# Retention and feed-forward of a four-stage transformer kernel: two programs made one, with scores issued one chunk ahead and feed-forward weight work on GpSimd

## What was changed

Retention and feed-forward become one program. Within the loop the scores of chunk c+1 and the projection of chunk c+2 are issued ahead of the output of chunk c, and the state has two buffers. The norm works on pairs of row tiles, with a transpose bank for each pair, and its steps are placed within the loops. Four LoRA products stand ahead of the first projection, the other four within the loop; ScalarE copies them out of PSUM and GpSimd adds them to the dequantised weights and makes the low parts. The attention's operand preparation comes behind that work on GpSimd. VectorE keeps the key and query gain products. The high and low parts of the up weights share a buffer with the attention's second weight set, and the clearing of the experts' rows is queued behind the loads. The diff, cut to its core:

```diff
+class PairNorm:
+
+
+    def __init__(self, nc, ctx, tag, x_tok, xT_h, xT_l, ident, banks, spent):
+        sb = lambda n, s: ctx.enter_context(nc.sbuf_tensor(f"{tag}_{n}", s, F32))
+        sem = lambda n: spent.append(ctx.enter_context(nc.semaphore(f"{tag}_{n}"))) or spent[-1]
+        self.stats, self.mv = sb("stats", [P, NT, 6]), sb("mv", [P, NT, 2])
+        self.var, self.power, self.rstd = sb("var", [P, NT]), sb("power", [P, NT]), sb("rstd", [P, NT])
+        self.x, self.xT_h, self.xT_l, self.ident, self.banks = x_tok, xT_h, xT_l, ident, banks
+        self.s_stats, self.s_mv, self.s_rstd = sem("stats_done"), sem("mv_done"), sem("rstd_done")
+        self.s_x, self.s_tr, self.s_hi, self.s_lo = sem("x_done"), sem("tr_done"), sem("hi_done"), sem("lo_done")
+
+    def dve_moments(self, dve, t):
+
+        dve.bn_stats(self.stats[:, t, :], self.x[:, t, :]).then_inc(self.s_stats, 1)
+        dve.wait_ge(self.s_stats, t + 1)
+        dve.bn_aggr(self.mv[:, t, :], self.stats[:, t, :]).then_inc(self.s_mv, 1)
+
+    def pool_power(self, pool):
+        pool.memset(self.power[:], -0.5).then_inc(self.s_rstd, 1)
+
+    def pool_rstd(self, pool, p):
+        cols = slice(2 * p, 2 * p + 2)
+        pool.wait_ge(self.s_mv, 2 * p + 2)
+        pool.tensor_scalar(self.var[:, cols], self.mv[:, cols, 1], LN_EPS, None, ALU.add).then_inc(self.s_rstd, 1)
+        pool.wait_ge(self.s_rstd, 2 * p + 2)
+        pool.tensor_tensor(self.rstd[:, cols], self.var[:, cols], self.power[:, cols], ALU.pow).then_inc(self.s_rstd, 1)
+
+    def dve_scale(self, dve, t):
+
+        dve.wait_ge(self.s_rstd, 2 * (t // 2) + 3)
+        dve.tensor_scalar(self.x[:, t, :], self.x[:, t, :], self.mv[:, t, 0:1], self.rstd[:, t:t + 1],
+                          ALU.subtract, ALU.mult).then_inc(self.s_x, 1)
+
+    def bank(self, p):
+        return self.banks[p].rearrange("p (k q) -> p k q", k=KD)
+
+    def tensor(self, pe, p):
+        pe.wait_ge(self.s_x, 2 * p + 2)
+        for j in range(2):
+            for k in range(KD):
+                last = pe.transpose(self.bank(p)[:, k, j * P:(j + 1) * P], self.x[:, 2 * p + j, k * P:(k + 1) * P],
+                                    self.ident)
+        last.then_inc(self.s_tr, 1)
+
+    def scalar_hi(self, act, p):
+        act.wait_ge(self.s_tr, p + 1)
+        act.activation(self.xT_h[:, :, 2 * p * P:(2 * p + 2) * P], self.bank(p), ACT.Copy).then_inc(self.s_hi, 1)
+
+    def dve_lo(self, dve, p):
+        cols = slice(2 * p * P, (2 * p + 2) * P)
+        dve.wait_ge(self.s_hi, p + 1)
+        dve.tensor_tensor(self.xT_l[:, :, cols], self.bank(p), self.xT_h[:, :, cols].bitcast(F32), ALU.subtract)\
+           .then_inc(self.s_lo, 1)
...
+    EARLY = 4
...
+    def load_lora(self, act, d):
+        for j, name in enumerate(("up", "down")):
+            act.dma_start(self.lora_a[j][:], d[f"f_{name}_a"]).then_inc(self.lora_loaded, 16)
+            act.dma_start(self.lora_b[j][:], d[f"f_{name}_b"]).then_inc(self.lora_loaded, 16)
...
-def retention_stage(nc, ps, x_tok, xT_h, xT_l, ident, ffn, operands, spent, d):
+def first_stages(nc, ps, x_tok, xT_h, xT_l, ident, ffn, operands, results, spent, d):
...
+        EARLY = ffn.EARLY
+        LATE = {3 + n - EARLY: n for n in range(EARLY, 8)}
+        ROWS_Q = HALF // P
...
+            pe.wait_ge(ffn.lora_loaded, 16 * 4)
+            for n in range(EARLY):
+                ffn.lora(pe, ps[:, 2 + n, :], n)
             pe.wait_ge(wqk_lo, 1)
...
             for c in range(NT):
-                pe.wait_ge(kg_done, c + 1)
                 pe.wait_ge(kv_done, 2 * c + 2)
-                if c >= 1:
-                    pe.wait_ge(fresh_done, c)
-                for g in range(2):
-                    last = pe.matmul(ps[:, 7, g * P:(g + 1) * P], kg[:, c % 2, g * P:(g + 1) * P],
-                                     kv[:, c % 2, D + g * P:D + (g + 1) * P], start=True, stop=True)
-                last.then_inc(state_mm, 1)
+                if c in LATE:
+                    ffn.lora(pe, ps[:, c % 2, :], LATE[c])
+                if c + 1 < NT:
+                    pe.wait_ge(kg_done, c + 1)
+                    if c >= 1:
+                        pe.wait_ge(fresh_done, c)
+                    for g in range(2):
+                        last = pe.matmul(ps[:, 7, g * P:(g + 1) * P], kg[:, c % 2, g * P:(g + 1) * P],
+                                         kv[:, c % 2, D + g * P:D + (g + 1) * P], start=True, stop=True)
+                    last.then_inc(state_mm, 1)
                 pe.wait_ge(qg_done, c + 1)
                 pe.wait_ge(state_done, c + 1)
-                pe.wait_ge(aT_done, c + 1)
                 if c >= 1:
                     pe.wait_ge(out_done, c)
                 for g in range(2):
-                    pe.matmul(ps[:, 6, g * P:(g + 1) * P], qgT[:, c % 2, g, :], state[:, g, :],
+                    pe.matmul(ps[:, 6, g * P:(g + 1) * P], qgT[:, c % 2, g, :], state[:, c % 2, g, :],
                               start=(g == 0), stop=False, skip_group_check=True)
+                if c + 1 < NT:
+                    scores(c + 1)
+                if c + 2 < NT:
+                    project(c + 2)
+                if c + 2 == NT:
+                    pe.wait_ge(kv_done, 2 * NT)
+                    pe.wait_ge(ffn.lora_done, 8)
+                    rnorm.tensor(pe, 0)
+                    rnorm.tensor(pe, 1)
+                pe.wait_ge(aT_done, c + 1)
                 for h in range(RH):
                     last = pe.matmul(ps[:, 6, h * RD:(h + 1) * RD], aT[:, c % 2, h % 4, h // 4, :],
                                      kv[:, c % 2, D + h * RD:D + (h + 1) * RD], start=False,
                                      stop=(h == RH - 1), skip_group_check=True)
                 last.then_inc(out_mm, 1)
-                if c + 1 < NT:
-                    scores(c + 1)
-                if c + 2 < NT:
-                    project(c + 2)
-
-            pe.wait_ge(ffn.loaded, 16 * ffn.N_LOADS)
-            pe.wait_ge(aT_done, NT)
-            for n in range(6):
-                ffn.lora(pe, ps, n)
-            pe.wait_ge(out_done, NT)
-            norm.tensor(pe)
+
+            pe.wait_ge(fresh_done, NT - 1)
+            rnorm.tensor(pe, 2)
+            pe.wait_ge(w_lo, 4)
+            for th in range(NHALF):
+                pe.wait_ge(rnorm.s_lo, 2 * th + 2)
+                for f in range(FT):
+                    n = th * FT + f
+                    if n >= 2:
...
+                    if n == 2:
+                        pe.wait_ge(out_done, NT)
+                        rnorm.tensor(pe, 3)
+                if th == 1:
+                    fnorm.tensor(pe, 0)
+                    fnorm.tensor(pe, 1)
+                pe.wait_ge(w_lo, 8)
...
+            def lora_copy(n, bank):
+                act.wait_ge(ffn.lora_mm, n + 1)
+                if n >= EARLY:
+                    act.wait_ge(w_full, n - EARLY + 1)
+                act.activation(ffn.lora_w[:, n % EARLY, :], bank, ACT.Copy).then_inc(ffn.lora_done, 1)
+
+            def weights_hi(n):
+                act.wait_ge(w_full, n + 1)
+                act.activation(piece(n, w_h), piece(n, w), ACT.Copy).then_inc(w_hi, 1)
+
+            for n in range(EARLY):
+                lora_copy(n, ps[:, 2 + n, :])
...
-            norm.scalar_hi(act)
+            for c in range(1, NT - 1):
+                if c in LATE:
+                    lora_copy(LATE[c], ps[:, c % 2, :])
+                if c - 1 < 4:
+                    weights_hi(c - 1)
+            for p in range(3):
+                rnorm.scalar_hi(act, p)
+            act.wait_ge(up_mm, 1)
+            for n in range(NHALF * FT):
+                act.wait_ge(relu_done, n + 1)
+                if n >= FT:
+                    act.wait_ge(down_mm, ROWS_Q)
+                act.activation(hid_h[:, n % FT, :], hid[:, n % 2, :], ACT.Copy).then_inc(hid_hi, 1)
+                if n < 4:
+                    weights_hi(4 + n)
+                if n == 3:
+                    rnorm.scalar_hi(act, 3)
+            for p in range(4):
+                fnorm.scalar_hi(act, p)
 
         @block.gpsimd
         def _(pool):
             pool.memset(state[:], 0.0).then_inc(state_zero, 1)
+            rnorm.pool_power(pool)
+            fnorm.pool_power(pool)
             pool.wait_ge(loaded, 16 * N_LOADS)
+
+            def weights_full(n):
+                pool.wait_ge(ffn.w_scaled, n + 1)
+                pool.wait_ge(ffn.lora_done, n + 1)
+                pool.tensor_tensor(piece(n, w), ffn.lora_w[:, n % EARLY, :], piece(n, w), ALU.add).then_inc(w_full, 1)
+
+            def weights_low(n):
+                pool.wait_ge(w_hi, n + 1)
+                pool.tensor_tensor(piece(n, w_l), piece(n, w), piece(n, w_h).bitcast(F32), ALU.subtract)\
+                    .then_inc(w_lo, 1)
+
+            for c in range(NT):
+                if c in (2, 4, 6):
+                    rnorm.pool_rstd(pool, c // 2 - 1)
+                if c >= 1:
+                    weights_full(c - 1)
```

(203 more changed lines are left out.)

90 lines of the change are left out of this document (4 added, 86 removed).

## The program it belongs to

```python
def _L0_attn_ref(x, Wq, bq, Wk, bk, Wv, bv):      # retention, 8 heads
    ...
    def step(Sstate, qkv):
        attn = jnp.einsum('bhid,bhjd->bhij', qi, ki) * D
        inner = jnp.einsum('bhij,bhjd->bhid', attn, vi)
        cross = jnp.einsum('bhid,bhde->bhie', qi * cross_scale[:, :, None], Sstate)
        S_new = chunk_decay[:, None, None] * Sstate + jnp.einsum('bhjd,bhje->bhde', ki * kv_scale[:, :, None], vi)
        return (S_new, inner + cross)

def _L0_ffn_ref(x1, ...):
    w_up = dequant4bit(w_up_q, w_up_scale).T
    y1 = x1 @ w_up + b_up + x1 @ w_up_lora_a @ w_up_lora_b
    x2 = jax.nn.relu(y1)
    w_down = dequant4bit(w_down_q, w_down_scale).T
    return x2 @ w_down + b_down + x2 @ w_down_lora_a @ w_down_lora_b

x = _layernorm(x + _L0_attn_ref(x, ...))
x = _layernorm(x + _L0_ffn_ref(x, ...))
x = _layernorm(x + _L1_attn_ref(x, ...))
x = _layernorm(x + _L1_ffn_ref(x, ...))
```

## Where the time went without the edit

| | before |
|---|---|
| median of 3 runs | 1166.74 us (1164.79 to 1167.05) |
| profiled execution | 1168.29 us, span 1166.3 us |
| mean granted TensorE clock | 0.939 of full |
| TensorE matmuls busy | 1049.8 us (90%) |
| VectorE busy | 788.7 us (68%) |
| ScalarE busy | 608.4 us (52%) |
| GpSimd busy | 577.3 us (50%) |

### Profiler output for the unedited kernel

How to read it: one execution, slowest core, us unless ns; L and a number is a source line. 1 busy time by engine, 2 the same in 40 slices (tenths; PEclk the granted TensorE clock), 3 DMA queues, 4 the chain that set the end, 5 groups by cost and what they waited for, 6 DMA issues and landing times. The chain is left out here.

```text
span 1166.3 us, 23016 instructions
## 1 busy us (share of the span) xinstructions
PE 1049.8 (90%) x6380; PEld 914.3 (78%) x6380; DVE 788.7 (68%) x1851; ACT 608.4 (52%) x1777; POOL 577.3 (50%) x638
## 2 busy tenths in 40 slices
PE   6888976999999999899999989999999998679990
PEld 4765875888888888788888878888888887569980
DVE  2866755776767777576777657677776775455676
ACT  3003223665666666566666656666656664136541
POOL 0520015555567466556756655665656453145076
PEclk9875987999999999999999999999999999569995
DMA  9505310102002011200201220020010101189982
GB/s 284 143 1 178 107 55 1 28 20 73 20 19 57 27 20 32 63 20 19 62 22 20 45 50 20 19 64 19 20 28 20 28 20 28 47 297 401 403 279 85
DMA packets 55338, 91.71 MB, mean 79 GB/s; under 512 B 15104, under 2 KB 33536, under 8 KB 54048
## 3 DMA queue, kind: packets, MB, share of 16 engines
q1 hardware_dynamic: 41904, 72.40, 20.8%
q10 hardware_dynamic: 10224, 9.31, 2.3%
q0 software_dynamic: 3072, 8.39, 2.2%
HBM read 79.59 MB, written 18.74 MB: 84 GB/s over the span
## 5 line engine op out<-in xcount | busy, mean ns | idle before, releaser
L945 ACT ACTIVATE a_probs<-ps,a_nbias 128x128 f32<-128x128 f32 (+7 forms) x256 | 192.8, 753 | 156.2 <-DVE a_nbias L1059 154.9
L1059 DVE CUSTOM_DVE_ANT_0 ps<-ps,a_mask,a_nqrs 128x128 f32<-128x128 f32 (+7 forms) x256 | 206.8, 822 | 62.4 <-issue 38.0
L1071 DVE TENSOR_TENSOR a_pT_l<-ps,a_pT_h 128x512 fp32r<-128x512 f32 x288 | 185.2, 685 | 92.5 <-ACT a_pT_h L955 92.4
L817 POOL TENSOR_TENSOR a_qsum<-a_qrot 128x512 f32<-128x512 f32 x64 | 82.1, 1283 | 233.9 <-DVE a_qrot L709 233.9
L955 ACT ACTIVATE a_pT_h<-ps 128x512 fp32r<-128x512 f32 x288 | 159.8, 620 | 11.2 <-PE ps L1216 10.4
L1216 PE MATMUL ps<-ident,a_probs 128*128 128x128 f32 x1152 | 154.9, 274 | 4.7 <-DVE a_pT_l L1071 3.7
L55 PE MATMUL ps<-a_kT_h,a_qT_h 128*128 128x512 f32 (+3 forms) x384 | 132.8, 346 | 14.1 <-issue 4.7
L1216 PEld LDWEIGHTS ps<-ident,a_probs 128*128 128x128 f32 x1152 | 130.2, 140 | 18.0 <-DVE a_pT_l L1071 7.9
L56 PE MATMUL ps<-a_kT_l,a_qT_h 128*128 128x512 f32 (+3 forms) x384 | 133.6, 348 | 0.0
L57 PE MATMUL ps<-a_kT_h,a_qT_l 128*128 128x512 f32 (+3 forms) x384 | 133.3, 347 | 0.0
L55 PE MATMUL ps<-a_pT_h,a_v_h 128*128 128x512 f32 x288 | 126.2, 438 | 0.0
(11 more groups left out here) (266 smaller groups left out, 2480.4 us busy)
## 6 DMA issues: line engine op xcount, KB each, us to landing
m_w<-in_m_w SPq DMA_DIRECT2D x63, 384.0 KB, 14.8
a_recip<-recip_rows SPq DMA_DIRECT2D x64, 256.0 KB, 3.7
a_wset<-in_a_wset SPq DMA_DIRECT2D x8, 1024.0 KB, 6.0
y_rows<-in_c_zero SPq DMA_DIRECT2D x1, 8064.0 KB, 27.6
y_rows<-m_yb ACTq DMA_DIRECT2D x63, 128.0 KB
r_xT<-in_xT SPq DMA_DIRECT2D x1, 1024.0 KB, 5.7
x_tok<-in_x SPq DMA_DIRECT2D x1, 1024.0 KB, 9.5
f_quant<-in_f_up_q SPq DMA_DIRECT2D x1, 1024.0 KB, 12.0
```

Of the source, the lines that this page charges most:

```text
L817: pool.tensor_tensor(qsum[:], qrot[:, 0, :], qrot[:, 1, :], ALU.add).then_inc(q_sum, 1)
L945: act.activation(probs[:, s % 2, h, 0:L], score_bank(s, h), ACT.Exp, scale=-1.0, bias=nbias[:, s % 2, h:h + 1], accum_out=total[:, s % 2, ...
L1059: dve.tensor_tensor_reduce(out=score_bank(s, hh), in0=score_bank(s, hh), in1=mask[:, S - L:S], scale=nqrs[:, s % 2, hh:hh + 1], scalar=-MA ...
L1071: dve.tensor_tensor(pT_l[:, u % FBUF, :], turn_bank(("p", s, kt)), pT_h[:, u % FBUF, :].bitcast(F32), ALU.subtract).then_inc(pT_lo, 1)
```

## A guess before measuring

Up to the attention, 166 us in, engines were taken to hand over serially with little overlap. Terms of minus 21, 4 and 3.5 and plus 5, 3 and 0.5 sum to minus 20 us: 1146.5 us, range 1138 to 1156.

## Timing with the edit

The edit saved 1.2% of the run time.

| | before | after |
|---|---|---|
| median | 1166.87 us (1164.79 to 1167.05) | 1150.29 us (1149.58 to 1157.13) |
| ratio of after to before | | 0.988, interval 0.9839 to 0.9922 |
| profiled execution, its span | 1168.29 us, 1166.3 us | 1157.13 us, 1155.3 us |
| attention's first matmul starts | 165.72 us | 157.40 us |

The kernel became 16.6 us faster. The profiled execution after the change is one of the longer ones: its mean granted TensorE clock was 0.937, where those near 1150 us had 0.944 to 0.947, so its trace shows less of the gain than the median.

The account below looks back on a forecast made before the run.

Parts of the forecast that it names:

- The gap: From last retention output to first feed-forward matmul: 24.0 us of serial work falls to 3 us, minus 21 us.
- The loop: Retention loop, 51.6 us: shorter GpSimd weight operations stretch VectorE less, four LoRA pieces enter on TensorE; net minus 4 us.
- the scores one chunk ahead: In the retention loop: scores issued a chunk early cover VectorE's waits for the output products; no size of its own.
- The start: Before the retention loop: four early LoRA pieces cost about 0.5 us.
- The feed-forward: Plus 5 us for the attention's operand preparation beside it, plus 3 us for scaling, splits and transposes put into it.
- The preparation's share: Some 21 us of GpSimd operand preparation beside the feed-forward, whose up-projection VectorE paces: estimated plus 5 us.
- the norm and weight work put into the feed-forward: Scaling, splits and transposes placed in the feed-forward: plus 3 us.
- The tail: Last feed-forward sum to attention's first matmul, 10.0 us: three quarters of the norm move under matmuls, minus 3.5 us.

## Review

### Why the total was right and much of the sum was not

The forecast was 1146.5 us, 1138 to 1156; 1150.3 us was measured. The main cause that stood in it, the emptied gap between the loop and the feed-forward, is not the main cause of the outcome.

**The main cause.** The largest step that the runs separate is that GpSimd's preparation of the attention's operands, some 21 us of work, leaves the retention loop for the feed-forward. The runs that show it have most of the serial work (four LoRA pieces, three of the norm's four pairs, the high and low parts of the up weights) put back behind the loop. With that and the preparation put back beside the loop, the merged kernel took 1161.9 us (ratio 0.9961 to before, 0.9941 to 0.9981). With the preparation in the feed-forward it took 1154.8 us (0.990, 0.9869 to 0.9931). The traces show the trade: the loop fell from 50.9 to 36.3 us, the feed-forward rose from 57.1 to 64.3 us. So 21 us cost 14.6 us beside the loop and 7.2 us beside the feed-forward, and the difference, 7.4 us, is near the 7.1 us between the medians. Beside GpSimd VectorE's operations with two SBUF inputs are stretched (a pair of state updates took 3.25 us, 0.61 us when alone), and VectorE is busy for 9.1 us more in the loop. TensorE runs short of work, 1.73 and 1.18 us of it in two stretches of 4.00 us, and its granted clock falls to the lower level, 0.51 in the second. That this idling and the clock make up the other 5.5 us is not measured apart. The other steps are smaller: by the ratio 4.5 us for the merging with the serial work behind the loop and the preparation beside it, and 4.5 us by the medians, 2.3 us by the ratios, for moving the serial work into the loop, which the intervals of those two kernels (around 0.990 and 0.988) don't separate. These are steps in one order; the emptied gap with the preparation still beside the loop was not tried.

The Trainium skill's page "SBUF — State Buffer", in its section "Who interferes with whom", says that a VectorE instruction with two inputs in SBUF contends with a GpSimd instruction that reads SBUF, and that one with at most one, outside its two-port modes, doesn't. The traces agree: a pair of state updates, which read two SBUF tiles, stretched fivefold, while the decay product, which reads its scores from PSUM, took 1.21 us beside the preparation and 1.22 us without. In which mode VectorE ran the norm's scaling, which reads one such tile and was stretched as well (2.63 against 0.73 us), no run here shows.

**The gap, forecast at minus 21 us.** It was right as a stretch, and small as a gain: from the last retention output to the first up matmul the time fell from 24.0 to 0.5 us, but with most of that work put back behind the loop the gap grew to 13.9 us, the loop fell from 50.4 to 36.3 us, and the attention started only 0.5 us later. The failed step is that the work moved into the loop costs next to nothing there: the forecast names LoRA pieces, moments and scaling in the loop, gives them no price of their own, and still has the loop fall. After the change TensorE was busy for 49.3 of the loop's 50.4 us at a clock of 0.72; the loop without the moved work had 33.5 us of work in 36.3 us at 0.95. How much of this is work and how much clock varies: the same loop code took 43.7 us at 0.85 in the run that only held the preparation back, so the moved work cost 7.4 us in that trace and 14.1 us in the other, against the 13.4 us that the gap shrank by.

**The loop, forecast at minus 4 us.** It fell by 1.2 us, as the sum of two large terms of opposite sign: the preparation's leaving (14.6 us less) and the moved work (14.1 us more). I had left out of the sum what the stretching beside GpSimd does to TensorE and its clock, and nearly all of what the moved work costs. I had also counted on the scores one chunk ahead to cover VectorE's waits. But VectorE was not busy for 12.5 us of the loop after the change, and for 12.0 us before it. With the scores put back behind the output the loop took 48.2 us against 50.4, and without the moved work 37.6 against 36.3, and the times (ratios 0.9856 against 0.988, and 0.990 against 0.990) are not separated. That step was wrong.

**The start, forecast at plus 0.5 us.** The first addition to x_tok came 5.8 us later. The forecast counted only the four LoRA pieces there; the failed term is their size, and the later loads were left out. The pieces waited for their loads until 9.12 us and then took 7.19 us, and the first projection started at 16.24 us, before the change at 10.84 us. With the pieces moved behind the projections it started at 13.03 us. So of the 5.8 us some 3.2 us are the pieces ahead of the projections and 2.2 us are inputs that were ready later, in a start with four more loads issued on a second queue; 0.4 us lie behind. Moving the pieces away did not help: there they took 4.75 us, the first scores waited for their copies, and the addition came another 4.9 us later.

**The feed-forward, forecast at plus 8 us.** It grew by 15.1 us (by 12.6 us with the preparation held until the first up-projection's end, at a clock of 0.94). The preparation's share was forecast at 5 us and measured at 7.2 us, between two traces whose clocks in the feed-forward were 0.94 without it and 0.87 with it. The mis-sized term is the norm and weight work put into the feed-forward, 3 us forecast: with the preparation back beside the loop the feed-forward still took 57.1 us against 48.2, so 8.9 us. Part of it stands in the changed kernel's timelines of VectorE, GpSimd and TensorE:

```profile
73.66 0.73 DVE L214 TENSOR_SCALAR x_tok<-x_tok,rn_mv,rn_rstd 128x256 f32<-128x256 f32 x2
...
93.99 2.63 DVE L214 TENSOR_SCALAR x_tok<-x_tok,rn_mv,rn_rstd 128x256 f32<-128x256 f32 x2
...
93.39 3.07 POOL L562 TENSOR_TENSOR f_w1l<-f_scale,f_w1h 128x512 fp32r<-128x512 f32 x2 [1.74 <-ACT f_w1h L517]
...
96.76 0.63 PE L224 MATMUL ps<-ident,x_tok 128*128 128x128 f32 x4 [2.67 <-DVE x_tok L214]
```

The last pair's scaling, 0.73 us for an earlier pair, takes 2.63 us beside GpSimd's weight split, and TensorE waits 2.67 us for it.

**The tail, forecast at minus 3.5 us**, fell by 4.6 us, from 10.0 to 5.4 us.

So the gap and the tail gained 3.6 us more than forecast, while the start, the loop and the feed-forward came out 15.2 us worse. In the changed kernel's trace this does not cancel: the stages up to the attention gain 8.3 us, where the sum had 20. That the median came out near the forecast is therefore in part luck. It holds more than that trace: in the run with the preparation held, whose median is 1149.1 us, the same stages gain 16.1 us (149.62 against 165.72). Most of the 7.8 us between these two traces lies in the loop, the same code at a clock of 0.85 and not 0.72, and the clock in the loop was no part of the sum.

### What to carry to other kernels

Before counting work moved out of a serial stretch as saved, look at how full the receiving stage's engines are: here a loop with 33.5 us of TensorE work in 36.3 us grew by 14.1 us in one trace and 7.4 us in another, when it took in work that had cost 13.4 us of gap. When GpSimd work must run somewhere, put it where the other engines lose least, and price it by what it stretches: 21 us of it cost 14.6 us beside one stage and 7.2 us beside the next. Undo a change part by part even where its total came out as forecast.

### What the runs showed of the hardware

The granted clock stayed low while TensorE was nearly always busy: over the changed kernel's loop it was busy for 49.3 of 50.4 us at a mean clock of 0.72, and the same loop code was granted 0.85 in another run, for 6.7 us less. In the slower of the two the clock was 0.50, half of full, from 50 to 66 us, with TensorE busy for 15.76 of these 16.00 us as the profile counts it, and for 6.85 of the 7.00 us ahead of them. What made the difference between those two executions isn't shown.
